# Stage A of an attention and expert kernel: prob's transposes and the scores behind the second qkv block, and a hint on the loops over tiles

### Which function is being tuned?

```python
shift = silu(t) @ W_ada.T + b_ada
h = _ln(x, ln1_g, ln1_b) + shift
qkv = (h @ Wqkv.T).reshape(b, n, 3, H, HD)
q = _ln(qkv[:, :, 0].transpose(0, 2, 1, 3), qn_g, qn_b)
k = _ln(qkv[:, :, 1].transpose(0, 2, 1, 3), kn_g, kn_b)
v = qkv[:, :, 2].transpose(0, 2, 1, 3)
scores = einsum('bhnd,bhmd->bhnm', q, k) / sqrt(HD)
attn = softmax(scores, axis=-1)
o = einsum('bhnm,bhmd->bhnd', attn, v)
x = x + o.transpose(0, 2, 1, 3).reshape(b, n, H * HD) @ Wout.T
tok = x.reshape(-1, d)
gate = softmax(tok @ Wgate.T, axis=-1)
vals, idx = top_k(gate.T, k_cap)          # k_cap = 1024 rows for each expert
...                                       # the chosen rows: layer norm, fc1, gelu, fc2,
...                                       # scaled by vals and added to tok
```

### What was edited?

On TensorE, the eight transposes of prob (tile i-4) move from behind the third qkv block to behind the second one (`qkv(i, u, 1)`), and the scores follow them; what the scores wait for is asked for just ahead of the last of these transposes. On VectorE, `reduce(0)` goes ahead of the two `subtract_max`, `copy_raw(3)` ahead of `reduce(1)` and `sum_probs(0)`, and `sum_probs(1)` behind `reduce(3)`. On ScalarE, the copy of `tokT` comes first, then `square(0)`, both copies of pT (`place_probs`), `square(1)` and the two exponentials. The loop over tiles of each engine is opened with `nc.Fori` for that engine and `hint_back_edge=True` instead of `eng.Fori`.

```diff
         def over_tiles(eng, step):
...
-            with eng.Fori(PEEL // UNROLL, (NT - AHEAD) // UNROLL) as j:
+            with nc.Fori(PEEL // UNROLL, (NT - AHEAD) // UNROLL, engines=(eng.engine,), hint_back_edge=True) as j:
...
                 copy_raw(1)
+                reduce(0)
                 subtract_max(0)
                 subtract_max(1)
-                reduce(0)
-                reduce(1)
                 copy_raw(2)
...
+                copy_raw(3)
+                reduce(1)
                 sum_probs(0)
-                copy_raw(3)
-                sum_probs(1)
                 reduce(2)
                 reduce(3)
+                sum_probs(1)
                 guess(i, u)
...
-                square(0)
-                square(1)
                 t = i - 6
                 if live(t):
...
                     nc.scalar.copy(tokT[:], tr_bank[1][:, 0:D].rearrange("p (k n) -> p k n", n=P)).then_inc(tokT_done, 1)
+                square(0)
+                place_probs(0)
+                place_probs(1)
+                square(1)
                 exponential(0)
-                place_probs(0)
                 exponential(1)
-                place_probs(1)
...
-            def four_transposes(i, k, src, full):
+            def four_transposes(i, k, src, full, ready=None):
                 tr_wait(pe, i, k)
                 for c in range(4):
+                    if c == 3 and ready is not None:
+                        ready(i)
                     last = nc.tensor.transpose(tr_bank[k % 2][:, c * P:(c + 1) * P], src[:, c * P:(c + 1) * P], ident)
                 last.then_inc(full, 1)
...
-                qkv(i, u, 1, scores_ready)
+                qkv(i, u, 1)
+                t, r = i - 4, (u - 4) % 2
+                if live(t):
+                    for half in range(2):
+                        pe.wait_ge(prob_done, 2 * t + half + 1)
+                        four_transposes(i, 2 + half, prob[:, r, half * BANK:(half + 1) * BANK], pt_full,
+                                        scores_ready if half else None)
+                else:
+                    scores_ready(i)
                 scores(i, u)
                 qkv(i, u, 2)
-                t, r = i - 4, (u - 4) % 2
-                if live(t):
-                    for half in range(2):
-                        pe.wait_ge(prob_done, 2 * t + half + 1)
-                        four_transposes(i, 2 + half, prob[:, r, half * BANK:(half + 1) * BANK], pt_full)
                 qkv(i, u, 3)
```

More of the change, by code:

```diff
@@ L858, in step @@
                     last.then_inc(gt_full, 1)
-                qkv(i, u, 1, scores_ready)
-                scores(i, u)
-                qkv(i, u, 2)
+                qkv(i, u, 1)
                 t, r = i - 4, (u - 4) % 2
@@ L865, in step @@
                         pe.wait_ge(prob_done, 2 * t + half + 1)
-                        four_transposes(i, 2 + half, prob[:, r, half * BANK:(half + 1) * BANK], pt_full)
+                        four_transposes(i, 2 + half, prob[:, r, half * BANK:(half + 1) * BANK], pt_full,
+                                        scores_ready if half else None)
+                else:
+                    scores_ready(i)
+                scores(i, u)
+                qkv(i, u, 2)
                 qkv(i, u, 3)
```

### Where does the old version spend its time?

How to read it: one execution, slowest core, us unless ns; L and a number is a source line. 1 busy time by engine, 2 the same in 40 slices (tenths; PEclk the granted TensorE clock), 3 DMA queues, 4 the chain that set the end, 5 groups by cost and what they waited for, 6 DMA issues and landing times. The chain is left out here.

```text
span 1816.7 us, 49273 instructions
## 1 busy us (share of the span) xinstructions
PE 1605.7 (88%) x17136; PEld 1373.6 (76%) x17136; DVE 1284.8 (71%) x2854; ACT 1066.1 (59%) x2219; POOL 963.7 (53%) x1601
## 2 busy tenths in 40 slices
PE   5999899999999899899999999997546999999998
PEld 4787787777778777787777778786445998888897
DVE  8877777767867777777867867765586666657753
ACT  3767666756766666666766766765203555554453
POOL 6754454554455455454555445553203776656773
PEclk8999999999999999999999999998656999999999
DMA  4000010010010010010010001000200443333332
GB/s 136 19 22 25 26 36 26 28 34 26 25 33 29 25 34 28 25 37 26 25 37 26 25 30 32 22 28 28 91 23 25 94 95 83 83 66 66 78 71 24
DMA packets 56740, 76.94 MB, mean 42 GB/s; under 512 B 8160, under 2 KB 50400, under 8 KB 54496
## 3 DMA queue, kind: packets, MB, share of 16 engines
q1 hardware_dynamic: 44256, 56.92, 9.7%
q0 software_dynamic: 12288, 17.05, 5.8%
HBM read 48.51 MB, written 25.43 MB: 41 GB/s over the span
## 5 line engine op out<-in xcount | busy, mean ns | idle before, releaser
L769 PE MATMUL bank<-w_hi,h_hi 128*128 128x512 f32 x768 | 340.9, 444 | 27.4 <-issue 23.1
L337 POOL TENSOR_TENSOR prob<-prob,p_inv 128x512 f32<-128x512 f32 x128 | 133.7, 1044 | 402.2 <-DVE p_inv L495 402.2
L769 PE MATMUL bank<-w_lo,h_hi 128*128 128x512 f32 x768 | 310.1, 404 | 0.0
L769 PE MATMUL bank<-w_hi,h_lo 128*128 128x512 f32 x768 | 309.2, 403 | 0.0
L349 POOL TENSOR_TENSOR raw<-raw,rstd 128x512 f32<-128x512 f32 x256 | 259.6, 1046 | 5.0
L647 ACT ACTIVATE sq<-raw 128x512 f32<-128x512 f32 x256 | 154.0, 624 | 155.5 <-DVE raw L458 155.2
L820 PE MATMUL bank<-const_sb,raw 128*128 128x128 f32 x1024 | 147.1, 276 | 80.0 <-ACT pT L666 79.2
L458 DVE COPY raw<-bank 128x512 f32<-128x512 f32 x256 | 174.5, 682 | 54.4 <-PE bank L769 52.1
L820 PEld LDWEIGHTS bank<-const_sb,raw 128*128 128x128 f32 x1024 | 118.6, 145 | 102.9 <-issue 94.2
L769 PEld LDWEIGHTS bank<-w_hi,h_hi 128*128 128x128 f32 x768 | 148.5, 193 | 58.4 <-issue 25.4
L666 ACT COPY pT<-bank 64x256 f32<-64x256 f32 x512 | 187.9, 367 | 6.1
(11 more groups left out here) (150 smaller groups left out, 4338.4 us busy)
## 6 DMA issues: line engine op xcount, KB each, us to landing
tokx<-row SPq DMA_DIRECT2D x64, 132.0 KB, 1.8
xs<-in_x SPq DMA_DIRECT2D x64, 128.0 KB, 2.2
xr<-in_x SPq DMA_DIRECT2D x64, 128.0 KB, 2.2
out_x<-tok SPq DMA_DIRECT2D x64, 128.0 KB, 2.0
f_raw<-in_fc1T SPq DMA_DIRECT2D x8, 1024.0 KB
f_raw<-in_fc2T SPq DMA_DIRECT2D x8, 1024.0 KB, 5.0
raw<-in_wqkvT SPq DMA_DIRECT2D x4, 512.0 KB, 5.6
v_sb<-in_wqkvT SPq DMA_DIRECT2D x2, 512.0 KB, 8.0
```

The costliest lines, as they stand in the source:

```text
L337: nc.gpsimd.tensor_tensor(part, part, p_inv[:, half, :].unsqueeze(2).broadcast_to((P, HB, SEQ)), ALU.mult).then_inc(prob_done, 1)
L769: last = nc.tensor.matmul(qkv_bank[b % 3][:], hh[:, r, k, :], ww[:, k, cut], start=n == 0, stop=n == 3 * KD - 1)
```

### How long did it take before?

| | before |
|---|---|
| time, median of 3 | 1821.69 us (1821.47 to 1823.01) |
| profiled execution | 1818.61 us, span 1816.7 us |
| TensorE (PE) busy | 1605.7 us, 88% of the span |
| VectorE (DVE) busy | 1284.8 us, 71% |
| ScalarE (ACT) busy | 1066.1 us, 59% |
| GpSimd (POOL) busy | 963.7 us, 53% |
| mean granted TensorE clock | 0.954 of full speed |

### Did it help?

The edit saved 6.8% of the run time.

| | after |
|---|---|
| time, median | 1698.95 us (1694.77 to 1700.06), beside 1822.35 us for the kernel before (its three executions and a fourth) |
| ratio to before | 0.9319, interval 0.9301 to 0.9336 |
| span of the profiled execution | 1698.1 us |

A forecast was written before the change was run, and what follows sets the result against it. TensorE was taken to bound stage A's tile loop (busy 71.6 of 78.2 us). 1821.7 - 79 = 1743 us without the hint's gain, about 1705 with all; 1712 us predicted as small waits reappear, 8 in 10 from 1692 to 1752.

The forecast's parts named there:

- The whole wait, about 79 us: Tile loop of stage A: TensorE's q transposes waiting for ScalarE's pT copies, 79.2 us over 63 steps, counted as wholly removed.
- Twelve edges cost about 38 us: Loop back edges: TensorE stands 1.7 us, then 3.2 us at granted clock 0.52 lose 1.5 us; twelve cost about 38 us.
- the sum that ends at 1705 us: Whole kernel: 1821.7 - 79 = 1743 us without the hint's gain, about 1705 with all of it.
- Somewhat over half a chance: Back edges: chance given to the hint taking most of TensorE's gap, and with it the slow stretch; trace shows nothing of it.
- The likeliest lies near 1712, since some small waits should reappear: Whole kernel: likeliest time near 1712 us, above the 1705 with all of the hint's gain, as small waits return.
- VectorE sits 2.87 us before tok, so 1.26 us less leaves it slack: Each step on VectorE: it idles 2.87 us before tok, so a step 1.26 us shorter still leaves slack.
- The way to the other side: Scores 1 us later delay VectorE's work until projections or attention wait over 2 us per step: 1840 us; slower: chance 0.04.
- ScalarE then first copying tokT: Banks for the moved prob transposes: free by 627.8, as tokT's source is done at 626.6 and ScalarE then copies tokT first.

### Why was the prediction right, and which of its terms were off?

The forecast was 1712 us (1692 to 1752); 1698.95 us was measured. Its sum was 1821.7 less 79 for the new orders and less at most 38 for the hint, and 7 us back for small waits. The orders gave 97 us, 18 more than their term; the hint gave 27, 11 less than its term; the 7 were not needed. So two errors of opposite sign cancel in part in the 13 us by which the forecast missed.

**The main cause.** TensorE bounds the loop, and in each step it stood 1.26 us on the mean before the second half of the q transposes, until ScalarE had copied the transposed probabilities (pT) out of the PSUM bank that both use in turn. In the new order the transposes of prob come one qkv block and the scores earlier, and ScalarE takes the copies ahead of the exponentials. TensorE's wait for the copies fell from 79.2 us to 0.3, its plain step from 18.68 to 17.29 us. With these orders alone the kernel took 0.9469 of its time, 97 of the 123 us. The remaining 27 us are the prefetch hint on TensorE's loop: added last, it takes the time from 0.9469 of the kernel before to 0.9319, and TensorE's idle time at the twelve back edges from 21.5 us to about 1.

**"The whole wait, about 79 us": right in kind, too small in size.** It was taken from the list of waits, 79.2 us over 63 steps. The orders gave 97 us. Two terms were missing.

First, the plain step lost 1.39 us. The 1.26 of the forecast is the mean over 63 waits, with longer ones around the edges; in a plain step the list has 1.18 us. The other 0.21 us were busy time (17.50 us in the plain step before, 17.29 after). Before, the eight q transposes ran as four, the wait, and four:

```profile
633.12 0.64 PE L820 MATMUL bank<-const_sb,raw 128*128 128x128 f32 x4
634.94 0.63 PE L820 MATMUL bank<-const_sb,raw 128*128 128x128 f32 x4 [1.18 <-ACT pT L666]
```

After, the eight take 1.07 us in one piece. In sum the q and k transposes kept TensorE busy for 147.1 us before and 135.3 after, at a mean duration of 276 and 275 ns each. So a wait that parts a group of pipelined matmuls cost more here than the idle time put down to it, about 12 us in the whole.

Second, without the hint the steps with back edges themselves grew cheaper under the new orders. Of the last 56 steps the first 51, which hold all twelve edges, exceeded plain ones by 43.0 us before and by 29.4 with the orders alone. The gap stayed (23.1 and 21.5 us in 12), but a stretch of half clock followed nine of the twelve gaps before and three with the new orders. An edge with such a stretch took about 1.7 us more than one without. The length of the gap does not decide it: before, 1.75 us was followed by half clock and 1.93 was not; with the new orders 1.79 was and 2.15 was not. That the fuller step keeps the clock up fits this, as it fits the run with ScalarE's copies ahead of the exponentials alone (TensorE busy for 17.51 of 18.03 us, four of twelve gaps), but it was not isolated. These counts are of one execution each, and executions differ: seven of the kernel before had a mean granted clock of 0.952 to 0.957, four with the orders alone 0.957 to 0.961.

**"Twelve edges cost about 38 us": near as a sum (43.0 us counted with the step behind each edge), by a wrong count.** One edge was read and taken twelve times; a half clock followed only nine. All of it was given to the hint in the sum that ends at 1705 us. The hint took 28 us alone (0.9844) and 27 on top of the orders. It leaves about 1 us of the gaps and none of the half clock behind them, but a step with an edge is still about 0.4 us longer than a plain one.

**"Somewhat over half a chance" for the hint: the trace before could not say more; the runs do.** With the hint alone TensorE's idle time of 23.1 us at the edges fell to little over 1 us, and with the hint on TensorE's loop only the whole change kept its time (0.932). So the idle time ended by "issue" was TensorE's own at its branch.
**"The likeliest lies near 1712, since some small waits should reappear": wrong.** This allowance of 7 us is about half of the miss of 13. No wait of TensorE came back step by step: it is busy for all 17.29 us of a plain step. One new wait stood in one step behind the loop, 1.89 us for VectorE's hf with half clock behind it; with the half clock it cost about 4 us in the execution profiled. The orders alone and the whole change with the hint on TensorE only did not have it.

**"VectorE sits 2.87 us before tok, so 1.26 us less leaves it slack": right, with less slack than the sum gives.** VectorE's wait for the projection fell to 0.95 us per step (46.9 us in 49 between 200 and 1050 us). In all, VectorE's idle time in a plain step fell from 4.44 us (18.68 less 14.24 busy) to 2.18 (17.29 less 15.11): 1.39 us by the shorter step, and 0.87 because VectorE was busy for longer, two small operations above all, which start under GpSimd's work (the last section). With VectorE's old order kept, the plain step was 17.29 us all the same.

**The way to the other side**, a VectorE pushed back by later scores, did not occur. A real danger beside it was not named: TensorE's new order without ScalarE's costs 172 us, since the transposes then meet the bank that waits for the tokT copy (79.9 us) and the copies of pT still start behind an exponential (123.5 us). "ScalarE then first copying tokT" stood in the forecast as a fact about a free bank; by that run it looks like a condition of the gain, but no run moved the tokT copy alone.

### What carries over to other kernels?

Where one engine bounds a loop and the chain shows a small wait that comes back in every step, ask when the engine that releases it starts, and move both ends: the producer's work earlier in one program and its reader ahead of less urgent work in the other. Here the reader's copies put ahead of the exponentials alone gave 46 us, the producer's order alone cost 172, and the full orders of both with VectorE's gave 97. Ask whether idle time ended by "issue" at a loop's first instruction is the price of the branch (here it fell from 23.1 us to about 1 with the hint), look at the granted clock of the microseconds behind it at more than one edge, and put a prefetch hint on the loop of the bounding engine.

### What did the runs show of the hardware?

VectorE was busy for 64 us longer after (1348.9 against 1284.8 us), with the same instructions. Two small operations carry it, here as the trace of after and then that of before has them (duration ns min/median/max):

```profile
L440 DVE CAST h_hi<-hf x64: 294/894/1195, 16.2 to 1090.8; 128x256 fp32r<-128x256 f32 x64
L388 DVE TENSOR_SCALAR rstd<-nhalf x72: 153/885/979, 7.5 to 1178.2; 128x34 int32<-128x34 int32 x59, 128x1 int32<-128x1 int32 x8, 128x33 int32<-128x33 int32 x5
```

```profile
L440 DVE CAST h_hi<-hf x64: 293/294/580, 16.4 to 1206.6; 128x256 fp32r<-128x256 f32 x64
L388 DVE TENSOR_SCALAR rstd<-nhalf x72: 153/183/184, 7.7 to 1297.0; 128x34 int32<-128x34 int32 x59, 128x1 int32<-128x1 int32 x8, 128x33 int32<-128x33 int32 x5
```

In the timeline of after, both now start while GpSimd is at work:

```profile
617.56 2.09 POOL L349 TENSOR_TENSOR raw<-raw,rstd 128x512 f32<-128x512 f32 x2
617.94 0.81 DVE L440 CAST h_hi<-hf 128x256 fp32r<-128x256 f32 x1
...
628.25 1.08 POOL L337 TENSOR_TENSOR prob<-prob,p_inv 128x512 f32<-128x512 f32 x1 [0.96 <-DVE p_inv L495]
628.64 0.72 DVE L388 TENSOR_SCALAR rstd<-nhalf 128x34 int32<-128x34 int32 x1 [0.22 <-DVE nhalf L378]
```

GpSimd's product on prob ends at 629.33, and the guess of rstd, 0.18 us of work, ends at 629.36; the cast ends at 618.75, and the last of GpSimd's products on raw starts at 618.6, so that the one under which the cast began ended about there. Both of VectorE's operations read one source in SBUF and write to SBUF. The Trainium skill (SBUF — State Buffer, section "SBUF: two separate sides") says that VectorE's modes that use a second port share that port with GpSimd, and that the one who has it keeps it for a whole instruction. The durations agree with such a lock; no run here took GpSimd's work away, so it is argued and not shown. One comparison speaks for it: with the new orders of TensorE and ScalarE but VectorE's old one, where the guess of rstd does not start under one of GpSimd's products, its median is 183 ns, as before, while GpSimd has the same work. VectorE's busy time in the plain step rose by 0.87 us, which cost this kernel nothing, since 2.18 us of idle time are left there.

A gap of TensorE of 1.7 to 2.2 us at a back edge is not always followed by half clock: nine of twelve were in the kernel before, and three of twelve with the new orders (1.4 to 2.2 us). In the one read closely, the 3.2 us behind the gap ran at 0.52 of full speed, which is the 1.2 GHz level against 2.4 within rounding. In the trace of the kernel before, the two steps at and behind an edge took 3.8 to 4.2 us more than two plain ones where half clock followed the gap, and 2.2 to 2.4 us more where it did not, so each such stretch lost about 1.7 us.
